# First attention of a two-layer kernel: split parts copied by halves of four heads, a second part buffer, and another order on GpSimd

### What does this kernel compute?

```python
x = x + attention(layernorm(x))                  # x: 2 x 512 x 256
def attention(x):                                # 16 heads of 16 dims
    q, k, v = heads(x @ Wq.T + bq), heads(x @ Wk.T + bk), heads(x @ Wv.T + bv)
    probs = softmax(q @ k.T / 4)
    return merge(probs @ v) @ Wo.T + bo
```

### Which lines change?

The eight heads of a copied part are cut in two halves of four, each with copies and a semaphore of its own; the columns of the projection are put in an order (half, dim, head) in which a half is 64 neighbouring partitions. All copies of the first halves of a pair of projections are issued before those of the second, and TensorE waits for the half that a unit of four heads needs. Batch 1 has a part buffer of its own, in a place where a weight piece arrives later, which waits for it. GpSimd sets the constant rows of KP before the third parts of batch 0, and adds the output bias to the rows after these instead of after the third parts of batch 1.

```diff
-        PC = part(R3, 0, 4, 3 * S, dt=BF16)
+        PC = [part((R3, R4)[b], (0, 11008)[b], 4, 3 * S, dt=BF16) for b in range(B)]
-        parts_moved = sems("parts_moved", 8)
+        parts_moved = [sems(f"parts_moved{i}_", 2) for i in range(8)]
...
-            def move_part(i, k):
+            def move_part(i, k, hg):
                 qk, b, m = proj_key(i)
                 sp.wait_ge((part1_done, part2_done, part3_done)[k], i + 1)
                 for g in groups[qk][k]:
-                    sp.dma_start((QP, KP)[qk][b][HD * g:HD * g + HD, HP * m:HP * m + HP, :],
-                                 PC[:, i % 4, S * k:S * k + S]).then_inc(parts_moved[i], 16)
+                    sp.dma_start((QP, KP)[qk][b][HD * g:HD * g + HD, HP * m + 4 * hg:HP * m + 4 * hg + 4, :],
+                                 PC[b][64 * hg:64 * hg + 64, i % 4, S * k:S * k + S]).then_inc(parts_moved[i][hg], 16)
-            def move_pair(i):
+            def move_pair(i, hg):
                 for j, k in ((i, 0), (i + 1, 0), (i, 1), (i, 2), (i + 1, 1), (i + 1, 2)):
-                    move_part(j, k)
-            move_pair(0)
-            move_pair(2)
+                    move_part(j, k, hg)
+            for i in (0, 2):
+                for hg in range(2):
+                    move_pair(i, hg)
...
             def ffn0_weights(c):
                 cols = slice(704 * c, 704 * c + 704)
+                if cols.stop > 11008 >= cols.start:
+                    for i in range(4, 8):
+                        for hg in range(2):
+                            sp.wait_ge(parts_moved[i][hg], 96)
...
                     if u < 2:
-                        move_pair(4 + 2 * u)
+                        for hg in range(2):
+                            move_pair(4 + 2 * u, hg)
...
             def third_part(i):
                 pool.wait_ge(part2_done, i + 1)
-                if i >= 4:
-                    pool.wait_ge(parts_moved[i - 4], 96)
...
-            for i in range(4):
-                third_part(i)
-            pool.wait_ge(part3_done, 4)
+            pool.wait_ge(consts, 5)
             for b in range(B):
                 g.memset(KP[b][KR:KR + 3, :, :].rearrange("p h t -> p (h t)").bitcast(F32), TWO_ONES)\
                     .then_inc(consts, 1)
                 pool.wait_ge(consts, 6 + b)
+            for i in range(4):
+                third_part(i)
+            pool.wait_ge(in_rows0, 32)
+            for b in range(B):
+                pool.wait_ge(xn_done, TB * (b + 1))
+                xs = X[:, TB * b:TB * b + TB, :]
+                g.tensor_tensor(xs, xs, bo_row.unsqueeze(1).to_broadcast([P, TB, H]), ALU.add)\
+                    .then_inc(bias_added, 1)
...
             for i in range(4, 8):
                 third_part(i)
-            pool.wait_ge(in_rows0, 32)
-            for b in range(B):
-                pool.wait_ge(xn_done, TB * (b + 1))
-                xs = X[:, TB * b:TB * b + TB, :]
-                g.tensor_tensor(xs, xs, bo_row.unsqueeze(1).to_broadcast([P, TB, H]), ALU.add)\
-                    .then_inc(bias_added, 1)
...
-                    if qt == 0 and g % 2 == 0:
-                        for i in (4 * b + g, 4 * b + g + 1):
-                            pe.wait_ge(parts_moved[i], 96)
+                    if qt == 0:
+                        for i in (4 * b + g // 2 * 2, 4 * b + g // 2 * 2 + 1):
+                            pe.wait_ge(parts_moved[i][g % 2], 96)
...
-    by_dim = np.arange(256).reshape(2, 8, 16).transpose(0, 2, 1).reshape(256)
+    by_dim = np.arange(256).reshape(2, 2, 4, 16).transpose(0, 1, 3, 2).reshape(256)
```

More of the change, by code:

```diff
@@ L612, in third_part @@
                 pool.wait_ge(part2_done, i + 1)
-                if i >= 4:
-                    pool.wait_ge(parts_moved[i - 4], 96)
-                g.tensor_tensor(PC[:, i % 4, 2 * S:3 * S], RES[:, i % 2, :], PC[:, i % 4, S:2 * S],
+                pc = PC[i // 4][:, i % 4, :]
+                g.tensor_tensor(pc[:, 2 * S:3 * S], RES[:, i % 2, :], pc[:, S:2 * S],
                                 ALU.subtract).then_inc(part3_done, 1)
-            for i in range(4):
-                third_part(i)
-            pool.wait_ge(part3_done, 4)
+            pool.wait_ge(consts, 5)
             for b in range(B):
@@ L660, in _ @@
                 third_part(i)
-            pool.wait_ge(in_rows0, 32)
-            for b in range(B):
-                pool.wait_ge(xn_done, TB * (b + 1))
-                xs = X[:, TB * b:TB * b + TB, :]
-                g.tensor_tensor(xs, xs, bo_row.unsqueeze(1).to_broadcast([P, TB, H]), ALU.add)\
-                    .then_inc(bias_added, 1)
-            pool.wait_ge(parts_moved[7], 96)
+            for i in range(4):
+                for hg in range(2):
+                    pool.wait_ge(parts_moved[i][hg], 96)
             g.memset(HS[0:P // 2, MS - 1, :], 0.0).then_inc(hidden_zero, 1)
@@ L750, in first_part @@
                 bank = wait_filled(act, ("qk", i))
-                if i >= 4:
-                    act.wait_ge(parts_moved[i - 4], 96)
-                s.activation(PC[:, i % 4, 0:S], ps[:, bank, :], ACT.Identity, bias=bias_col[:, qk, m:m + 1])\
+                s.activation(PC[b][:, i % 4, 0:S], ps[:, bank, :], ACT.Identity, bias=bias_col[:, qk, m:m + 1])\
                     .then_inc(part1_done, 1)
@@ L757, in second_part @@
                 wait_drained(act, ("qk", i))
-                s.activation(PC[:, i % 4, S:2 * S], RES[:, i % 2, :], ACT.Copy).then_inc(part2_done, 1)
+                s.activation(PC[i // 4][:, i % 4, S:2 * S], RES[:, i % 2, :], ACT.Copy).then_inc(part2_done, 1)
             norm_sqrt(0, 0)
@@ L991, in remainder @@
                 v.scalar_tensor_tensor(RES[:, i % 2, :], ps[:, bank, :], bias_col[:, qk, m:m + 1],
-                                       PC[:, i % 4, 0:S], ALU.add, ALU.subtract).then_inc(drained[bank], 1)
+                                       PC[b][:, i % 4, 0:S], ALU.add, ALU.subtract).then_inc(drained[bank], 1)
             def take_v(b, pr):
```

### What does the profiler show before the change?

How to read it: one execution, slowest core, us unless ns; L and a number is a source line. 1 busy time by engine, 2 the same in 40 slices (tenths; PEclk the granted TensorE clock), 3 DMA queues, 4 the chain that set the end, 5 groups by cost and what they waited for, 6 DMA issues and landing times.

```text
span 488.3 us, 6674 instructions
## 1 busy us (share of the span) xinstructions
PE 430.6 (88%) x2234; PEld 250.1 (51%) x2234; DVE 244.4 (50%) x551; ACT 170.1 (35%) x351; POOL 91.7 (19%) x102
## 2 busy tenths in 40 slices
PE   7677697999899897999999989899885769999994
PEld 5442322233422373577777647656664536666663
DVE  5358977688483247322222247875865213333332
ACT  2502455677468821213333561422022111111110
POOL 2751500000000001730000078200000600211112
PEclk9979989799999999999999999999995879999998
DMA  6992979565370000529993232530000451221000
GB/s 196 119 117 25 123 90 271 194 221 176 129 261 2 2 0 16 190 97 315 322 317 124 73 101 75 207 149 1 3 1 0 173 175 33 66 69 44 13 15 1
DMA packets 33408, 55.01 MB, mean 113 GB/s; under 512 B 5469, under 2 KB 22111, under 8 KB 33248
## 3 DMA queue, kind: packets, MB, share of 16 engines
q1 hardware_dynamic: 30480, 47.23, 36.3%
q0 software_dynamic: 2896, 7.36, 4.5%
HBM read 32.55 MB, written 16.54 MB: 101 GB/s over the span
## 4 chain that ended last, share of the span: by engine, by line
PE 72%; DVE 12%; DMA 5%; issue 4%; ACT 2%; SPq 2%; POOL 2%; POOLq 0%; DVEq 0%; ACTq 0%
PE ps L1357 46%; PE ps L1470 5%; DVE MX L1018 5%; PE ps L1417 4%; PE ps L1451 4%; PE ps L1570 2%; PE ps L1542 2%; PE ps L1664 2%; POOL sorted_x L678 2%; DMA R<-NMT 2%; DMA R<-R 1%; PE ps L1687 1%; PE ps L1343 1%; SPq L501 1%; PE ps L1373 1%
## 5 line engine op out<-in xcount | busy, mean ns | idle before, releaser
L1357 PE MATMUL ps<-R 128*128 (+1 forms) x520 | 158.2, 448 | 3.4 <-DVE R L1222 1.8
L1357 PEld LDWEIGHTS ps<-R 128*128 128x128 f32 x520 | 94.8, 192 | 40.2 <-issue 28.8
L1018 DVE TENSOR_REDUCE MX<-ps 128x1 f32<-128x512 f32 x128 | 79.9, 682 | 22.8 <-PE ps L1417 22.8
L787 ACT ACTIVATE R<-ps 128x512 f32<-128x512 f32 x128 | 67.2, 604 | 32.8 <-PE ps L1451 32.7
L1175 DVE TENSOR_TENSOR R<-ps,R 128x176 f32<-128x176 f32 (+1 forms) x38 | 18.2, 480 | 98.6 <-PE ps L1357 58.2
L1417 PE MATMUL ps<-R 96*128 96x512 bf16 x128 | 49.8, 404 | 13.6 <-issue 7.0
L678 POOL DMA_INDIRECT sorted_x<-rows_all,slot x24 | 24.1, 1003 | 179.0 <-DVE slot L1140 172.3
L1451 PE MATMUL ps<-R 99*128 99x512 bf16 x128 | 47.1, 393 | 3.6 <-DMA R<-NMT 3.0
L1357 PE MATMUL ps<-XT,R 128*128 128x512 f32 x88 | 39.1, 596 | 3.2 <-DVE R L1222 3.2
L855 ACT ACTIVATE R<-ps 128x176 f32<-128x176 f32 (+1 forms) x38 | 16.3, 428 | 67.2 <-PE ps L1357 67.2
L1417 PEld LDWEIGHTS ps<-R 96*128 96x128 bf16 x128 | 12.7, 101 | 50.4 <-issue 26.3
(11 more groups left out here) (195 smaller groups left out, 460.7 us busy)
## 6 DMA issues: line engine op xcount, KB each, us to landing
R<-in_ffn SPq DMA_DIRECT2D x16, 512.0 KB, 4.9
R<-in_ffn SPq DMA_DIRECT2D x20, 352.0 KB, 5.4
R<-R SPq DMA_DIRECT2D x48, 128.0 KB, 6.9
sorted_x<-blank SPq DMA_DIRECT2D x8, 514.0 KB, 3.9
R<-in_gate SPq DMA_DIRECT2D x1, 4096.0 KB, 14.5
R<-sorted_x SPq DMA_DIRECT2D x15, 257.0 KB, 2.9
sorted_x<-blank SPq DMA_DIRECT2D x12, 256.0 KB, 2.5
R<-sorted_x SPq DMA_DIRECT2D x23, 128.0 KB, 3.6
```

The costliest lines, as they stand in the source:

```text
L787: s.activation(PT[:, i % NPT, :], ps[:, bank, :], ACT.Exp, scale=1.0 / HD ** 0.5)\
L1018: v.reduce_max(MX[:, u, h, qt:qt + 1], ps[:, bank, :], AX.X).then_inc(drained[bank], 1)
L1357: ins = t_.matmul(out, lhsT, rhs, start=n == 0, stop=n == len(pairs) - 1, **kw)
```

### How long did it take before?

| what | before |
|---|---|
| median of 3 runs | 492.4 us (490.88 to 495.07) |
| profiled execution, its own time | 490.01 us |
| its span | 488.3 us |
| TensorE matmul busy | 430.6 us (88%) |
| VectorE / ScalarE / GpSimd busy | 244.4 / 170.1 / 91.7 us |
| DMA, slices 2 and 3 (12.2 to 36.6 us) | 119 and 117 GB/s, nine tenths busy or more |
| the copies L501 | 48 of 128 KB, median 6.9 us from issue to landing |
| the negated maxima L537, 10 to 100 us | 12 of 4 KB, median 2.0 us from issue to landing |

### What was predicted before the run?

SyncE's single ordered queue was taken to bound the kernel at the third unit's wait: 75.0 us of issue plus about 9.5 gives 84.5 instead of 85.8, leaving about 1.3 us of gain; 491.0 us predicted, between 486 and 495.5.

### Did it help?

Run time went up by 1.8%.

| what | before | after |
|---|---|---|
| median | 492.4 us (490.88 to 495.07) | 501.81 us (499.72 to 503.87, 5 runs) |
| ratio | | 1.018, 95% interval 1.0132 to 1.0229 |
| profiled execution / its span | 490.01 / 488.3 us | 503.87 / 502.1 us |
| first copy leaves SyncE | 11.84 us | 19.00 us |
| first score maxima on TensorE | 27.49 us | 28.79 us |

What follows compares the result with a forecast made beforehand.

Steps and rivals of the forecast that it cites:

- the 7 us of memsets go into a time when GpSimd is idle: At the start, on GpSimd: setting KP's constant rows earlier, 7 us of memsets, was to fall in GpSimd's idle time.
- The first score maxima 5 us earlier, as four heads' halves are copied first: First attention on TensorE: with twelve half copies issued first, the maxima were to start at 22 us instead of 27.49.
- GpSimd's bias addition moved off VectorE's split of the second unit's maxima, 3.4 us won: VectorE's 16-column subtraction, 2.10 us under the bias addition against 0.17 elsewhere; moving the addition was to return some 3.4 us.
- Most of the gain ends in the third unit's wait: Third unit's maxima, behind all 96 copies in SyncE's queue: most of 8.4 us was to end there, about 1.3 us remaining.
- The forecast of 84.5 us: Third unit's wait: copies and two groups of maxima issued by 75.0 us, then about 9.5 us; 84.5 instead of 85.8 us.
- The way to the slower side that was named: SyncE's issue: at 0.74 us a half, TensorE stands still until 96 us, kernel about 502 us; slower by over 1%: 0.14.

### Why was the prediction wrong?

The prediction was 491.0 us, between 486 and 495.5; the kernel took 501.8 us.

**The main cause: GpSimd's memsets on KP's constant rows, moved ahead of the third parts, hold VectorE at the start.** They cost between 4.7 us (moved alone in the kernel before: 498.45 against 493.77 us) and 7.3 us (put back in the changed kernel: 494.49 against 501.81 us). The step that failed is the sentence that the 7 us of memsets go into a time when GpSimd is idle, which put their cost at nothing. GpSimd was idle; VectorE was not. It was to scale the first normalised rows then, and these four instructions took 6.22 us under the memsets against 1.38 us without them. The first projection, the first split and the first copy of split parts into the operands QP and KP stand behind them, and SyncE's list is full from the first copy on, so nothing took the delay up: between executions with like first projections the first copy left at 14.17 us without and 19.00 us with the memsets ahead, 4.8 us apart. The hint was in the prediction itself, which counted a 16-column subtraction of VectorE held to 2.10 us under GpSimd's bias addition, and did not ask what else of VectorE would come to lie under what was moved.

The Trainium skill states the rule that bears on it, in "SBUF — State Buffer", section "Who interferes with whom": VectorE and GpSimd share a pair of SBUF ports, and of a VectorE instruction in a two-port mode, which tensor_scalar can enter, and a GpSimd instruction the one that issues first keeps the pair for its whole length while the other "fully blocks". The trace agrees: one scaling ended with each of the two memsets (at 8.22 and 11.81 us, the memsets at 8.06 and 11.66 us), while VectorE's statistics of the same rows kept 0.38 us each, two of them under the first of these memsets (4.49 to 5.24 us).

**The first score maxima 5 us earlier, as four heads' halves are copied first: right, but from a later start.** From the first copy to the first maxima it took 15.65 us before (27.49 - 11.84) and 9.79 us after (28.79 - 19.00): 5.9 us won. With the memsets put back the first maxima stood at 23.96 us.

**GpSimd's bias addition moved off VectorE's split of the second unit's maxima, 3.4 us won: right.** The split is no longer held (0.17 us instead of 2.10), TensorE's wait behind it fell by 3.4 us (4.21 to 0.83), and moving the addition alone made the kernel faster by 0.9%, 4.3 us.

**Most of the gain ends in the third unit's wait: right in mechanism, too small in size.** The forecast let the scores of the third unit of four heads wait for SyncE's list, which issues all 96 copies ahead of this unit's maxima, with 0.62 us for the issue of a half copy. 48 took 30.99 us, 24 took 16.41 and 15.23 us: 62.6 us for 96 instead of 59.5, or 0.65 us each, what a whole copy cost. Halving the bytes did not shorten the issue, and so the issue came to set the pace: 64 KB every 0.65 us are about 100 GB/s, the 98 to 101 GB/s that moved from 20 to 36 us, with the DMA engines busy 0.3 of the time; whole copies had moved 123 GB/s with these engines busy throughout (18 to 24 us). From the last copy to the third unit's scores it took 10.2 us (85.57 to 95.75) instead of 9.5. The forecast of 84.5 us and the measured 95.75 us differ by 11.25 us: 7.16 in the first copy's time, 3.1 in the issues, 0.7 in the landing, the rest in gaps. Of the 7.16 us the trace gives 4.84 to the held scaling and 1.7 to the first projections, which took longer up to the first copy (4.43 us instead of 2.77); they were as slow, 4.6 us, in two executions without the memsets ahead. With the memsets put back the stretch from the first copy to the third unit's scores was 76.4 us against 74.0 before: where the forecast had 1.3 us left of its gain, it lost 2.4.

**Halves as a net loss.** Without the memsets in the way, the changed kernel was as fast as the kernel before, 494.49 against 493.77 us (ratio 1.0025, 0.9991 to 1.0059), though the bias addition moved alone gives 489.51 us; halves and second buffer thus cost 5.0 us. Where they cost it is shown: with 24 of the 96 copies taken from ahead of the third unit's maxima to behind them, the kernel took 484.72 us, 9.8 us less.

**The way to the slower side that was named**, 0.74 us an issue and about 502 us, gave the time by luck and not the reason: in no group of copies did an issue take more than 0.68 us in the mean.

What stays open: why the memsets cost 4.7 us in one pair of kernels and 7.3 in the other. The intervals, some 3 us either way, allow one price, and in the traces the first copy moves by 4.8 and 4.9 us where the first projections ran alike. The second buffer was not tried by itself, nor were whole copies spread over four units.

### What carries over to other kernels?

Before moving work into an engine's idle time, lay the other engine's timeline over the new place: GpSimd work costs nothing only where VectorE has no instruction that it holds. Where one queue issues everything in order and a half costs as much to issue as a whole, as it did here, cutting copies in two doubles the issue time ahead of each later, urgent copy; count the issues ahead of the next waiter, and put behind it all that is needed later. An earlier start is worth nothing until the wait that ends last moves with it.

### What did the runs show of the hardware that was not expected?

- The issue of these copies cost SyncE the same for 64 KB as for 128 KB: 0.65 us each (30.99 us for 48, 15.62 us for 24); the landing fell from 6.9 to 2.6 us in the median.
- A memset on three partitions alone, 3.55 us long, held a VectorE instruction on all 128 partitions for its whole length: with the memset from 8.12 to 11.66 us, a scaling that takes 0.4 us elsewhere ran from 8.13 to 11.81 us.
- An addition of VectorE with one operand from PSUM and one from SBUF was not held: that of the V bias, which ran from 27.70 us under GpSimd's bias addition (26.89 to 31.20 us), took 0.69 us as before.
- The start varies by itself: in the kernel with only the bias addition moved, which starts as the kernel before, the first eight transposes took 2.30 us instead of 1.74, the first projection matmuls 1.06 us each instead of 0.59, and the first copy left 2.4 us later. The granted clock reads full, 2.4 GHz, from 6 to 16 us in both. But with only the memsets moved it reads half, 1.2 GHz, from 10 to 18 us, and the same matmuls took 1.06 us under it. So the lower clock is the likely cause of the late start, though the clock row does not show it there; what set it is not shown.
